# Sampling stage of a fused image block: distances and tents on GpSimd, first weights in three parts, products ahead of the last convolution

## The edit

Three things are edited.

The distances of half images 1 to 3 are written by GpSimd, those in x straight into `tx`. ScalarE takes their Abs, and GpSimd then computes `min(|d|, 1) - 1`, which is the tent with its sign turned; the two turned signs cancel in the product. The buffers `disty` get one place for each half image. Half image 0 stays on VectorE and ScalarE.

The first step's weights are written in three parts, one ahead of the arithmetic of the flag and two behind it, before the branch; TensorE transposes each part as it comes. It does so after six of eight window copies and two filling matmuls instead of after all eight and the same two into another bank.

TensorE does the products of step n ahead of the convolution of step n-1, with a wait of the products for the copy of `samp`.

```diff
+        def tents_pool(pool):
+            def distances(jh):
+                pool.wait_ge(sem("c_oms"), jh + 1)
+                nc.gpsimd.tensor_tensor(tx[:, jh, :, :], offset_x(jh), gridx, ALU.subtract).then_inc(sem("p_dx"), 1)
+                nc.gpsimd.tensor_tensor(disty[:, jh, :, :], offset_y(jh), gridy, ALU.subtract).then_inc(sem("p_dy"), 1)
+            def minus_tents(jh):
+                for t, ready, done in ((tx, "p_ax", "p_tx"), (disty, "p_ay", "p_ty")):
+                    pool.wait_ge(sem(ready), jh)
+                    nc.gpsimd.tensor_scalar(t[:, jh, :, :], t[:, jh, :, :], 1.0, 1.0, ALU.min,
+                                            ALU.subtract).then_inc(sem(done), 1)
+            distances(1)
+            distances(2)
+            minus_tents(1)
+            distances(3)
+            minus_tents(2)
+            minus_tents(3)
+        def abs_later(act, n):
+            jh = n // K + 1
+            if jh < J * NH and n % K == 0:
+                act.wait_ge(sem("p_dx"), jh)
+                nc.scalar.activation(tx[:, jh, :, :], tx[:, jh, :, :], ACT.Abs).then_inc(sem("p_ax"), 1)
+            elif jh < J * NH and n % K == 1:
+                act.wait_ge(sem("p_dy"), jh)
+                nc.scalar.activation(disty[:, jh, :, :], disty[:, jh, :, :], ACT.Abs).then_inc(sem("p_ay"), 1)
...
         def row_weights(dve, jh):
-            dve.wait_ge(sem("s_ay"), jh + 1)
+            if jh:
+                dve.wait_ge(sem("p_ty"), jh)
+            else:
+                dve.wait_ge(sem("s_ay"), 1)
...
         def fit_dve(dve):
-            for n in range(NSTEP):
+            for n in range(1, NSTEP):
                 jh, ki = n // K, n % K
-                dve.wait_ge(sem("s_ty"), jh + 1)
-                dve.wait_ge(sem("s_tx"), jh + 1)
+                if ki == 0:
+                    dve.wait_ge(sem("p_tx"), jh)
+                    dve.wait_ge(sem("s_ty"), jh + 1)
                 if n >= 3:
                     dve.wait_ge(sem("f_tr"), n - 2)
-                if n == 0:
-                    distance_y(1)
-                    distance_x(dve, 1)
-                elif ki == 1 and jh + 1 < J * NH:
+                step_weights(n).then_inc(sem("f_w"), 1)
+                if ki == 1 and jh + 1 < J * NH:
                     sigmoid_mask(dve, link, jh + 1)
-                    if jh + 2 < J * NH:
-                        distance_y(jh + 2)
-                        distance_x(dve, jh + 2)
                 elif ki == 2 and jh + 1 < J * NH:
                     row_weights(dve, jh + 1)
...
         def fit_act(act):
                 if n:
                     keep(n - 1)
-                if ki == 2 and jh + 2 < J * NH:
-                    tent_y(act, jh + 2)
-                elif ki == 0 and jh + 1 < J * NH:
-                    if jh == 0:
-                        tent_y(act, 1)
-                    abs_x(act, jh + 1)
-                elif ki == 1 and jh + 1 < J * NH:
-                    relu_x(act, jh + 1)
+                abs_later(act, n)
...
         def fit_pe(pe):
                 for u in range(K * BP):
+                    if n == 0 and u % BP == 0:
+                        pe.wait_ge(sem("f_w0"), u // BP + 1)
...
                 pe.wait_ge(sem("f_smt"), n + 1)
+                if n:
+                    pe.wait_ge(sem("f_samp"), n)
...
+            pe.wait_ge(sem("f_xt"), DG * (J * NH - 1))
+            keep_clock(2, 0)
+            transposes(0)
             pe.wait_ge(sem("f_xt"), DG * J * NH)
-            keep_clock(2, 5)
-            transposes(0)
             for n in range(NSTEP):
                 if n + 1 < NSTEP:
                     transposes(n + 1)
+                products(n)
                 if n:
                     convolve(n - 1)
-                products(n)
             convolve(NSTEP - 1)
...
             row_weights(dve, 0)
+            dve.wait_ge(sem("s_ty"), 1)
+            dve.wait_ge(sem("s_tx"), 1)
+            first_weights(slice(0, 1))
             dve.wait_ge(sem("c_fitt"), 1)
             link(nc.vector.tensor_reduce(fitm[0:1, 1:2], ps[0:1, 0, 0:P], AX.X, ALU.max))
             nc.vector.tensor_scalar(fiti[:, :], fitm[0:1, 1:2], mid, None, ALU.is_le).then_inc(sem("c_fit"), 1)
+            first_weights(slice(1, 2))
+            first_weights(slice(2, K3))
             by_fit(dve, fit_dve, wide_dve)
```

More of the change, by code:

```diff
@@ L180, in metaformer_kernel @@
         tx = sb("tx", [P, J * NH, KBG, W])
-        disty = sb("disty", [P, 2, KBG, SROWS])
+        disty = sb("disty", [P, J * NH, KBG, SROWS])
         distw = sb("distw", [P, 2, KBG, WROWS])
-        distx = sb("distx", [P, 2, KBG, W])
+        distx = sb("distx", [P, KBG, W])
         smat = sb("smat", [P, 3, K3 * BP, P])
@@ L775, in by_fit @@
                 wide_run(eng)
[L777 to L789, removed]
+        YSHAPE, XSHAPE = [P, KBG, SROWS], [P, KBG, W]
@@ new lines, in offset_y, with offset_x, first_distances @@
+        def offset_y(jh):
+            return om[:, jh, 0, :].unsqueeze(2).broadcast_to(YSHAPE)
+        def offset_x(jh):
+            return om[:, jh, 1, :].unsqueeze(2).broadcast_to(XSHAPE)
+        gridy, gridx = (g.unsqueeze(1).broadcast_to(shape) for g, shape in (
+            (cst[:, CA["grid"][0]:CA["grid"][0] + SROWS], YSHAPE), (const("grid"), XSHAPE)))
+        def first_distances():
+            nc.vector.tensor_tensor(disty[:, 0, :, :], offset_y(0), gridy, ALU.subtract).then_inc(sem("s_dy"), 1)
+            nc.vector.tensor_tensor(distx[:, :, :], offset_x(0), gridx, ALU.subtract).then_inc(sem("s_dx"), 1)
@@ L798, in row_weights, with tent_y, abs_x, relu_x @@
         def row_weights(dve, jh):
-            dve.wait_ge(sem("s_ay"), jh + 1)
-            nc.vector.tensor_tensor(ty[:, jh, :, :], disty[:, jh % 2, :, :],
+            if jh:
+                dve.wait_ge(sem("p_ty"), jh)
+            else:
+                dve.wait_ge(sem("s_ay"), 1)
+            nc.vector.tensor_tensor(ty[:, jh, :, :], disty[:, jh, :, :],
                                     msk[:, jh, :].unsqueeze(2).broadcast_to([P, KBG, SROWS]),
                                     ALU.mult).then_inc(sem("s_ty"), 1)
-        def tent_y(act, jh):
-            act.wait_ge(sem("s_dy"), jh + 1)
-            d = disty[:, jh % 2, :, :]
+        def tent_y(act):
+            act.wait_ge(sem("s_dy"), 1)
+            d = disty[:, 0, :, :]
             nc.scalar.activation(d, d, ACT.Abs).then_inc(sem("s_achain"), 1)
-            act.wait_ge(sem("s_achain"), jh + 1)
+            act.wait_ge(sem("s_achain"), 1)
             nc.scalar.activation(d, d, ACT.Relu, bias=1.0, scale=-1.0).then_inc(sem("s_ay"), 1)
[L812 to L820, removed]
+        def abs_x(act):
+            act.wait_ge(sem("s_dx"), 1)
+            nc.scalar.activation(distx[:, :, :], distx[:, :, :], ACT.Abs).then_inc(sem("s_ax"), 1)
+        def relu_x(act):
+            act.wait_ge(sem("s_ax"), 1)
+            nc.scalar.activation(tx[:, 0, :, :], distx[:, :, :], ACT.Relu, bias=1.0, scale=-1.0).then_inc(sem("s_tx"), 1)
         def window_transposes(jh, bank):
@@ L846, in metaformer_kernel, with step_weights, first_weights @@
         NSTEP = J * NH * K
+        def step_weights(n, part=slice(0, K3)):
+            jh, ki = n // K, n % K
+            count = part.stop - part.start
+            us = slice(BP * DG * (K * ki + part.start), BP * DG * (K * ki + part.stop))
+            shape = [P, count * BP * DG, SROWS, W]
+            return nc.vector.tensor_tensor(
+                smat[:, n % 3, BP * part.start:BP * part.stop, :].rearrange("p u (g r c) -> p (u g) r c", g=DG, c=W),
+                ty[:, jh, us, :].unsqueeze(3).broadcast_to(shape), tx[:, jh, us, :].unsqueeze(2).broadcast_to(shape),
+                ALU.mult)
+        def first_weights(part):
+            step_weights(0, part).then_inc(sem("f_w0"), 1)
         def fit_dve(dve):
             link = Chain(dve, sem("s_dchain"))
-            for n in range(NSTEP):
+            for n in range(1, NSTEP):
                 jh, ki = n // K, n % K
-                dve.wait_ge(sem("s_ty"), jh + 1)
-                dve.wait_ge(sem("s_tx"), jh + 1)
+                if ki == 0:
+                    dve.wait_ge(sem("p_tx"), jh)
+                    dve.wait_ge(sem("s_ty"), jh + 1)
                 if n >= 3:
                     dve.wait_ge(sem("f_tr"), n - 2)
[L856 to L861, removed]
-                if n == 0:
-                    distance_y(1)
-                    distance_x(dve, 1)
-                elif ki == 1 and jh + 1 < J * NH:
+                step_weights(n).then_inc(sem("f_w"), 1)
+                if ki == 1 and jh + 1 < J * NH:
                     sigmoid_mask(dve, link, jh + 1)
-                    if jh + 2 < J * NH:
-                        distance_y(jh + 2)
-                        distance_x(dve, jh + 2)
                 elif ki == 2 and jh + 1 < J * NH:
@@ L903, in transposes @@
                 bank = 3 * (n % 2)
-                pe.wait_ge(sem("f_w"), n + 1)
+                if n:
```

(27 more changed lines are left out.)

## The computation

```python
om = conv2d(xr, w_off) + b_off               # 54 channels for every position
o1, o2, m = split(om, 3, axis=1)             # offsets in y and x, and a mask
mask = sigmoid(m)
ys, xs = o1 + base_y, o2 + base_x            # where each of the 9 taps looks
sampled = bilinear(xr, ys, xs) * mask        # zero outside of the image
out = einsum('bgcphw,ogcp->bohw', sampled, wr) + b
```

## Where the time went without the edit

| what | value |
|---|---|
| time, median of three runs | 147.49 us (145.82 to 148.49) |
| the profiled execution's own time | 145.32 us |
| its span in the profile | 143.5 us |
| TensorE busy | 120.1 us (84%) |
| VectorE busy | 76.2 us (53%) |
| ScalarE busy | 75.3 us (52%) |
| GpSimd busy | 15.7 us (11%) |
| granted TensorE clock from 64 us to 119.5 us | 1.00 of full |
| VectorE, `smat` (line 858), 12 times | 20.7 us, 1754 ns each |
| TensorE, transposes of `smat` (line 908), 144 times | 18.4 us |
| chain that ended last | TensorE 58%, VectorE 19%, issue 9%, ScalarE 8% |

### Its profile

How to read it: one execution, slowest core, us unless ns; L and a number is a source line. 1 busy time by engine, 2 the same in 40 slices (tenths; PEclk the granted TensorE clock), 3 DMA queues, 4 the chain that set the end, 5 groups by cost and what they waited for, 6 DMA issues and landing times.

```text
span 143.5 us, 3041 instructions
## 1 busy us (share of the span) xinstructions
PE 120.1 (84%) x1142; PEld 87.9 (61%) x1143; DVE 76.2 (53%) x156; ACT 75.3 (52%) x137; POOL 15.7 (11%) x31
## 2 busy tenths in 40 slices
PE   6977989989686878299799549998989968989872
PEld 5555756679313325293398449888979857758550
DVE  0289883369152342920869999949376004326232
ACT  3354775272030405982892978997975740266000
POOL 8990000039100000000000000000000000000000
PEclk9999999999999999879999999999999999999975
DMA  4533000001001000000000000000000000000002
GB/s 120 128 79 74 0 0 5 0 7 25 5 5 28 2 2 2 0 5 0 0 0 0 5 0 0 5 0 5 0 2 5 0 5 2 0 0 2 5 0 78
DMA packets 2653, 2.15 MB, mean 15 GB/s; under 512 B 1290, under 2 KB 2346, under 8 KB 2632
## 3 DMA queue, kind: packets, MB, share of 16 engines
q0 software_dynamic: 464, 0.67, 2.4%
q1 hardware_dynamic: 1880, 0.78, 2.0%
q10 hardware_dynamic: 288, 0.41, 1.0%
HBM read 1.60 MB, written 0.26 MB: 13 GB/s over the span
## 4 chain that ended last, share of the span: by engine, by line
PE 58%; DVE 19%; issue 9%; ACT 8%; DMA 2%; SPq 1%; DVEq 1%; another core or an unknown queue 0%
PE ps L464 9%; PE ps L908 9%; PE ps L829 5%; DVE smat L858 5%; PE ps L930 4%; PE ps L920 4%; PE ps L471 3%; PE ps L1232 2%; DMA bvrow<-in_L_conv_bv 2%; PE ps L284 2%; DVE smatT L691 2%; PE ps L479 2%; PE ps L610 2%; ACT smatT L886 2%; PE ps L273 2%
## 5 line engine op out<-in xcount | busy, mean ns | idle before, releaser
L858 DVE TENSOR_TENSOR smat<-ty,tx 128x1536 f32<-128x1536 f32 x12 | 20.7, 1754 | 6.0 <-issue 5.3
L464 PE MATMUL ps<-cst 128*128 128x256 f32 x82 | 21.4, 389 | 2.5 <-remote 1.2
L908 PE MATMUL ps<-cst,smat 128*128 128x128 f32 x144 | 18.4, 276 | 4.8 <-DVE smat L858 4.8
L886 ACT ACTIVATE smatT<-ps 128x1536 f32<-128x1536 f32 x12 | 17.4, 1448 | 8.4 <-PE ps L908 8.3
L908 PEld LDWEIGHTS ps<-cst,smat 128*128 128x128 f32 x144 | 15.6, 140 | 6.9 <-DVE smat L858 5.9
L464 PEld LDWEIGHTS ps<-cst 128*128 128x128 f32 x82 | 14.5, 190 | 6.8 <-issue 5.1
L930 PE MATMUL ps<-samp,wc 128*128 128x128 f32 x72 | 10.2, 278 | 1.2 <-ACT samp L878 1.2
L920 PE MATMUL ps<-smatT,xt 128*32 128x96 f32 x384 | 10.4, 249 | 0.0
L930 PEld LDWEIGHTS ps<-samp,wc 128*128 128x128 f32 x72 | 9.0, 191 | 1.6 <-ACT samp L878 1.6
L829 PE MATMUL ps<-cst,xwin 128*128 128x128 f32 (+1 forms) x48 | 7.1, 316 | 2.8 <-DVE xwin L728 2.8
L920 PEld LDWEIGHTS ps<-smatT,xt 128*32 128x32 f32 x384 | 7.8, 109 | 1.5 <-issue 0.2
(11 more groups left out here) (188 smaller groups left out, 194.9 us busy)
## 6 DMA issues: line engine op xcount, KB each, us to landing
cst<-in_cst ACTq DMA_DIRECT2D x1, 276.0 KB, 4.0
x<-in_x SPq DMA_DIRECT2D x2, 128.0 KB, 3.5
ew<-in_L_ffn_weight POOLq DMA_DIRECT2D x4, 64.0 KB, 2.3
ew<-in_L_ffn_weight POOLq DMA_DIRECT2D x1, 256.0 KB, 4.3
out<-fin SPq DMA_DIRECT2D x2, 128.0 KB, 1.7
cst<-in_cst ACTq DMA_DIRECT2D x1, 129.0 KB, 3.4
w<-in_L_ffn_ffn_w SPq DMA_DIRECT2D x2, 64.0 KB
a<-in_L_conv_w SPq DMA_DIRECT2D x1, 64.0 KB
```

Source lines behind the costliest of these rows:

```text
L464: nc.tensor.matmul(ps[:, bank, 0:N], weights, data, start=True, stop=True)
L858: nc.vector.tensor_tensor(smat[:, n % 3, :, :].rearrange("p u (g r c) -> p (u g) r c", g=DG, c=W), ty[:, jh, us, :].unsqueeze(3).broadcast ...
L886: nc.scalar.activation(smatT[:, n % 2, :, :, :].rearrange("p k g n -> p (k g n)"), ps[:, bank:bank + 3, :].rearrange("p b n -> p (b n)"), ...
L908: last = nc.tensor.transpose(ps[:, bank + u // BP, (u % BP) * P:(u % BP + 1) * P], smat[:, n % 3, u, :], ident)
```

## On the chip

The kernel now needs 7.8% more time.

| what | before | after |
|---|---|---|
| time, median (runs) | 146.55 us (10) | 157.35 us (10) |
| ratio, with its 95% interval | | 1.078 (1.071 to 1.085) |
| profiled execution, its span | 145.32 us, 143.5 us | 157.32 us, 155.0 us |
| GpSimd busy | 15.7 us | 41.0 us |
| TensorE busy | 120.1 us | 125.8 us |

The kernel became 7.8% slower. The ratio is taken over executions in the faster of two states that every kernel shows, so it is not quite the ratio of the two medians. The page of the changed kernel names a new member of the chain of waits. These are lines of it: the engines' busy times, the granted TensorE clock in tenths of full (PEclk, 40 slices), the shares of the chain that ended last, and the first costly groups of GpSimd (busy time, mean ns of one, idle time before and its releaser).

A forecast was written before the change was run, and what follows sets the result against it. The prediction took TensorE to bound the stage from step 3 on, with VectorE's weights for steps 0 and 3 deciding its start. Sum: 3.8 - 2.1 + 2.7 + 0.5 - 0.85 = +4.0 us, so 151.5 us, range 143.8 to 155.0.

The forecast's parts named there:

- The tents add about 0.5: Later half images: the tents moved to GpSimd were given about 0.5 us in the sum, beside the distances ahead of step 3's weights.
- From step 3 on TensorE bounds the stage: TensorE's transposes, products and convolutions follow almost without a gap, so a late start of step 3 reaches the end nearly whole.
- VectorE stands while GpSimd works: VectorE's weights, which read two SBUF tiles, were taken to stand while GpSimd runs; the rows cited did not show it.
- 3.8 - 2.1: Stage start: GpSimd's first two half images put flag and first weights 3.8 us back; the weights' parts return about 2.1.
- the distances in front of step 3: The third half image's distances on GpSimd, just ahead of step 3's weights, were to add 2.7 us.
- A GpSimd subtraction at one to three times a memset of its size: Distances on GpSimd: estimated from a 1.06 us memset of 1,152 elements, about 2.1 us; 2.7 with y for a half image.
- The tail, 0.85 us: Chain's end: pulling out the last-but-one convolution (0.94 us) was counted as a gain of 0.85 us.
- The other side, 144.1 us: Rival: VectorE's two-input work and GpSimd run side by side, step 3's transposes start near 85.3 us; no chance of its own.

## Review

### Why the prediction was wrong

I forecast slower by 4 us, to 151.5 us with a range up to 155.0; the change cost 10.8 us and took 157.35. The side was right. **The main cause is the second half of the tents on GpSimd, `min(|d|, 1) - 1`: 4.1 us in x and 1.2 us in y for a half image, in series between ScalarE's Abs and the weights of the next half image, three times.** With the tents alone put back on ScalarE, and the distances left on GpSimd, the kernel took 145.11 us, 0.996 of the kernel before, and the way from the first transposes to step 9's was 12.0 us shorter. With the tents alone left on GpSimd it took 157.12 us, 1.091. With one GpSimd subtraction in the tents' place, without the minimum and 2.5 us shorter for a half image, three stretches of the stage each became 2.2 to 2.6 us shorter.

- **"The tents add about 0.5": the step that failed.** I had priced GpSimd's subtractions and gave the tents no duration of their own. They measure 5.3 us a half image, and on GpSimd instead of ScalarE they cost 12.0 us, with all that their lateness brought on. I also did not follow the order in which they are released: ScalarE's Abs comes only after the copy of steps 3 and 6, so GpSimd is idle 7.6 and 7.1 us and the next half image's weights then wait for it. Steps 3 to 6 and 6 to 9 lost 4.15 and 2.88 us, which my sum did not contain.
- **"From step 3 on TensorE bounds the stage": true before, false after.** TensorE waited 6.42 us for weights at step 3, 2.27 at step 6 and 1.63 at step 9. Behind that longest wait the granted clock was 0.53 of full from 93.0 to 98.2 us, near the lower of its two levels (1.2 of 2.4 GHz), and step 3's transposes took 2.82 us instead of 1.53; behind the wait at step 6 the clock was 0.50 from 108.2 to 111.2 us. With TensorE kept busy in the waits and the clock at 1.00, the way from step 3's transposes to step 6's weights was 1.5 us shorter.
- **VectorE stands while GpSimd works: right as a mechanism; that the sizes met was luck.** At the first transposes I had a loss of 3.8 - 2.1 = 1.7 us, and 1.71 was measured. But the flag was 2.57 us late (77.43 us against 74.86), not 3.8, and 0.86 of that was back at the transposes, not the 2.1 that I gave to the parts: two terms too large, with opposite signs. For the distances in front of step 3 I had 2.7 us. In the changed kernel the row weights there took 2.39 us instead of 0.45 and the weights behind them 2.10 instead of 1.77, so 2.3; but they stood only because the tents had pushed them back beside these distances. With the tents back on ScalarE the row weights took 0.45 us and ended before the distances began. So the collisions with the distances do not make the change slow by themselves: with the distances alone on GpSimd the first transposes came 1.4 us later in the stage than before, and the kernel still took 0.996 of the time before.
- **A GpSimd subtraction at one to three times a memset of its size: right.** I had 2.1 us for 1,152 elements, and 2.17 was measured.
- **The tail, 0.85 us: right.** From step 9's transposes to the last convolution it was 11.89 us instead of 12.76. With all of GpSimd's new work undone, and the first weights in parts and TensorE's order kept, the kernel took 143.12 us, 0.985 (0.973 to 0.996) of the kernel before.
- **The other side, 144.1 us,** needed that GpSimd and VectorE run side by side, and a start of step 3's transposes at 85.3 us that I worked out from no row. They did not run so: a third of the first weights took 2.52 us beside a GpSimd distance, and 0.69 us in the kernel without GpSimd's work.

The Trainium skill states the rule for this, on the page SBUF — State Buffer, section "Who interferes with whom": a VectorE instruction with two SBUF inputs contends with a GpSimd instruction that reads SBUF, the ports they share are an exclusive lock, and the order of issue decides which of the two blocks. The trace agrees for VectorE: step 2's weights took 5.31 us instead of 1.76 beside a tent of 4.49 us in the run with the distances put back. It agrees for GpSimd too: with ScalarE's Abs moved ahead, a tent that began while VectorE was at a step's weights took 5.59 us instead of 4.1.

The Trainium skill's page GPSIMD Engine Reference, section 3.1, gives 2.6 cycles an element for two tensors and 1.8 for its best loop, at 1.2 GHz; for 1,152 elements that is, as an estimate, 2.5 and 1.7 us. The distance, with 2.17 us, is somewhat below the first. The section has no figure for the tent's form, one tensor with two scalars: it took 4.09 us with VectorE idle (99.06 to 103.15 us), so there the measurement decides.

What stays open: how the 1.6% (0.4 to 2.7) that the first weights in parts and TensorE's new order win divides between them (0.87 us of it lies at the tail), and whether tents on GpSimd could be placed so that they neither wait nor stop VectorE. Moving ScalarE's Abs ahead by one and two steps gave back part, 1.045 instead of 1.078, and left TensorE's wait of 6.41 us at step 3.

### What to carry to other kernels

Before work moves to an idle engine, price each of its operations by its own form, and write down what releases it and what it releases: an engine that is idle for 7 us and then holds the next weights for 5 is on the critical path, however low its busy share. Ask next what the receiving engine stops while it works; here one tent on GpSimd held a step's weights on VectorE for 5.31 us instead of 1.76. When a change bundles several edits, undo them one at a time: two of the edits here win 1.6%, the distances on GpSimd take most of that back (0.996 of the kernel before, against 0.985 without them), and the tents hid both.

### What the runs showed of the hardware that was not expected

- GpSimd's two-scalar operation on one tensor was slower than its two-tensor subtraction: 4.10 against 2.11 us for 1,152 elements in place, 1.17 against 0.67 for 288.
- Operations of VectorE differ beside GpSimd's distances: a reduction took the same 0.45 us as before, while an addition of a scalar to 288 elements took 0.89 instead of 0.31 us.
- An idle fp32 matmul of 128 columns came to 0.22 us and two entries in the trace (44 of them: 88 entries, 9.83 us), so entries are not a count of the matmuls in the program.
